# A vision-transformer layer on 8 cores: the convolution's running sum kept in PSUM, a shorter softplus series, full-row expert passes, and new lists of steps

## The chip, the cores and the metric

The kernel runs on all 8 cores of one Trainium2 chip. Each core takes 16 of the 128 images, and the cores exchange nothing. The metric is the device time of the slowest core in microseconds (us). Where runs are compared, each number is the median of several.

A core has five engines with a queue of instructions each, all worked off in order: TensorE (PE: matrix products, with a weight load PEld ahead of each product), VectorE (DVE), ScalarE (ACT), GpSimd (POOL) and SyncE (SP, which issues the DMAs here). They wait for one another by semaphores alone. TensorE writes its products to PSUM, of which the kernel uses eight banks; VectorE and ScalarE read and write PSUM, and in this kernel GpSimd works on SBUF only.

## The reference

What is computed, for each image of 196 tokens and 192 channels:

```
h = patches @ tok_W.T + tok_b + pos                       # 16x16 patches, 768 values each
h = h + attn(layernorm(h))                                # a Mamba-2 block
h = h + ffn(layernorm(h))                                 # a shared expert and 3 routed ones, top 2

attn(x):  xn = layernorm(x) * ln_w + ln_b
  z, xBC, dt = split(xn @ in_proj_w)                      # 384, 512, 6 columns
  xBC = silu(causal_conv1d(xBC, conv_w, conv_b))          # 4 taps along the tokens, per channel
  dt  = softplus(dt + dt_bias)                            # 6 heads
  y   = selective_scan(x, dt, -exp(A_log), B, C) + x * D
  y   = rmsnorm(y * silu(z)) * rms_w @ out_proj_w
  x + (y * sigmoid(xn @ gate_w + gate_b)) @ out_w + out_b
expert(x) = (silu(x @ gw) * (x @ uw)) @ dw                # 192 -> 384 -> 192, 4 experts
```

All inputs are float32. The convolution adds, for each channel, four shifted copies of its input, each times a weight of the channel, and a bias.

## The kernel before, in words

A core works on 8 groups of two images (392 tokens). Float32 products are made of float16 parts: a high part and what is left (names `_hi`, `_lo`), in three products for each.

The work on a group is cut into some 100 named **steps**, such as `x0` (a projection), `conv0`, `soft3`, `f5` (tile 5 of the 12 expert tiles), `d01` (a down product). A step can have instructions on several engines; each engine takes its own in the order of one common list. `ORDER` is the list of one turn. In a turn the steps of four stages run mixed: embedding, projections, convolution and softplus of group t (FRONT), the scan and the output projection of group t-1 (BACK), the experts and the store of group t-2 (LATE). `PROLOGUE` and `EPILOGUE` spell out the order of the first and the last turns (`step@group`). No program chooses anything at run time: a list that puts a step too early lets its engine wait.

**The three mix banks.** All matrix products but the experts' go to three PSUM banks in turn, in the order of the list (`BANK`, `MIX_BANKS`). The unit three places on uses the same bank, and TensorE waits for the semaphore that the bank is emptied. The experts have two banks for the gate, two for the up product, and one for the down product.

**Projection and convolution** (`project_x`, `convolve`, `tanh_conv`, `silu`; units `x0`, `x1`, `x2`, `bc`). TensorE projects into a mix bank. ScalarE copies it with a bias to `xpad` in SBUF (L646) and thereby empties the bank; then it writes tap 0 plus bias to `conv` in SBUF (L651). VectorE adds taps 1 to 3 in place in `conv` (L1014, three instructions, each waiting for the one before). ScalarE makes the `tanh` of it (L695), VectorE the SiLU (L1034).

**Softplus** (`soft0` to `soft13`): small VectorE instructions on 98 x 24 values, a series of eight terms (1, 1/3, ... 1/15) after an `exp` of ScalarE. The steps of the chain stand apart in the list, with other steps between them.

**Expert tile** (`f0` to `f11`): TensorE makes a gate and an up product, four full-row passes each (L1543 to L1546), and then one 64-row pass for each (L1548, L1549): the low weights of the last 64 channels of gate and of up lie in the two halves of one tensor, `gub_lo`. ScalarE makes the `tanh` of the gate (L767), VectorE multiplies it twice (L1218, L1227), ScalarE and GpSimd split the result (L775, L577), and `d` steps multiply it down (L1566 to L1568) into the one down bank, from which VectorE adds to `acc` (L1241). `t2a`, `t2b` transpose the experts' input; ScalarE copies it out of the bank (L608, L635).

**DMAs on SyncE**: the next group's patches at `embed1`, the result at `store`, and at `keep` seven moves of the residual rows into `acc` (L455), after the store of the group before. `d00` waits for these moves.

## Time and profile before

| | us |
|---|---|
| median of 3 runs | 570.76 (570.04 to 572.63) |
| the profiled execution | 571.32 |
| its span on the slowest core (core 4) | 569.3 |
| spans of all cores | 566.2 to 569.3 |
| PE, DVE, ACT, POOL busy | 505.8, 487.0, 357.8, 299.4 |

The span runs from the first to the last instruction of a core; about 2 us of the execution lie around it. Busy time is what an engine spends in instructions that compute; waits don't count in it, but an instruction that has begun and stands still does. Times in the rows are counted from the start of the span.

### The profile page before, as it was taken

Reading aid. Unit: us, or ns where it says so; the run is one execution under the profiler, and the core shown is the slowest. Engines: PE = TensorE matmul, PEld = TensorE weight load, DVE = VectorE, ACT = ScalarE, POOL = GpSimd, SP = SyncE. Lnnn points to the kernel's source line nnn. Section 1 sums busy time; section 2 is a strip of 40 time slices with the busy share of each in tenths; the row PEclk is TensorE's granted clock in tenths of the full one; section 3 lists DMA queues with packets and bytes.
Section 4 is the critical chain, followed back from the end, with each engine's and each line's share of the span. In section 5 each row is a group of like instructions: output and inputs, shape, how many; then the busy total and the mean of one; then the engine's idle time right before and its main releaser. Section 6 shows DMA issues by size and latency. Waiting matters only on the chain. (4 is left out here: it accounts for less than half of the span.)

```text
span 569.3 us, 12628 instructions; the slowest of 8 cores (566.2 to 569.3 us)
## 1 busy us (share of the span) xinstructions
PE 505.8 (89%) x4437; PEld 357.7 (63%) x4437; DVE 487.0 (86%) x1249; ACT 357.8 (63%) x909; POOL 299.4 (53%) x348
## 2 busy tenths in 40 slices
PE   1967488799899999999999999999999999999985
PEld 1945354655568666866667666866686667666654
DVE  3879888879698999989998999899999999977653
ACT  2167477469564975777585876587567757755331
POOL 8657255324952685338733784276534654483432
PEclk9859668979899999999999999999999999999999
DMA  8664020000001200030002100120000000100000
GB/s 243 194 170 139 1 86 0 23 1 2 2 1 37 93 1 2 12 116 3 1 1 80 50 1 2 38 93 1 2 22 22 2 2 1 43 2 1 32 13 24
DMA packets 9734, 22.20 MB, mean 39 GB/s; under 512 B 1382, under 2 KB 4582, under 8 KB 9672
## 3 DMA queue, kind: packets, MB, share of 16 engines
q1 hardware_dynamic: 9672, 21.41, 12.1%
q8 instruction: 35, 0.57, 0.4%
q14 instruction: 27, 0.22, 0.1%
...
## 5 line engine op out<-in xcount | busy, mean ns | idle before, releaser
L575 POOL TENSOR_TENSOR resth_lo<-fh,resth_hi 128x8 f16<-128x8 f32 x96 | 28.6, 297 | 118.2 <-ACT fh_hi L775 118.0
L577 POOL TENSOR_TENSOR fh_lo<-fh,fh_hi 128x384 f16<-128x384 f32 x96 | 88.9, 926 | 0.0
L1014 DVE SCALAR_TENSOR_TENSOR conv<-xpad,cols,conv 128x392 f32<-128x392 f32 x96 | 82.9, 866 | 2.3
L767 ACT ACTIVATE ft<-gate 128x392 f32<-128x392 f32 x96 | 47.2, 492 | 55.6 <-PE gate L1548 53.9
L1566 PE MATMUL down<-down_hi,fh_hi 128*128 128x192 f16 x288 | 71.4, 248 | 9.4 <-DVE acc L1241 8.8
L1218 DVE SCALAR_TENSOR_TENSOR ft<-ft,gate 128x392 f32<-128x392 f32 x96 | 53.5, 557 | 23.0 <-ACT ft L767 22.6
L1568 PE MATMUL down<-down_hi,fh_lo 128*128 128x192 f16 x288 | 70.9, 246 | 0.0
L1567 PE MATMUL down<-down_lo,fh_hi 128*128 128x192 f16 x288 | 70.9, 246 | 0.0
L1227 DVE TENSOR_TENSOR fh<-ft,up 128x392 f32<-128x392 f32 x96 | 52.6, 548 | 0.5
L775 ACT ACTIVATE fh_hi<-fh 128x384 f16<-128x384 f32 x96 | 49.3, 514 | 0.0
L1324 PE MATMUL mix<-tok_hi,pat_hi 128*98 128x192 f16 x192 | 36.1, 254 | 14.8 <-ACT pat_hi L603 11.8
L744 ACT ACTIVATE decay<-mix,ncum 98x196 f32<-98x196 f32 x96 | 40.9, 426 | 10.8 <-DVE wgt L1075 8.8
L695 ACT ACTIVATE convt<-conv 128x392 f32<-128x392 f32 x32 | 16.9, 529 | 45.0 <-DVE conv L1014 45.0
L1075 DVE SCALAR_TENSOR_TENSOR wgt<-decay,gm 98x588 f32<-98x588 f32 x48 | 42.2, 885 | 1.4 <-ACT decay L745 1.3
L517 POOL TENSOR_TENSOR pat_lo<-patches,pat_hi 128x1176 f16<-128x1176 f32 x15 | 38.2, 2562 | 5.0 <-ACT pat_hi L603 4.8
L1566 PEld LDWEIGHTS down<-down_hi,fh_hi 128*128 128x128 f16 x288 | 28.0, 97 | 20.1 <-DVE acc L1241 11.0
...
L1324 PE MATMUL mix<-tok_lo,pat_hi 128*98 128x192 f16 x192 | 36.0, 253 | 0.0
L1324 PEld LDWEIGHTS mix<-tok_hi,pat_hi 128*98 128x98 f16 x192 | 24.7, 129 | 15.5 <-issue 15.5
L1241 DVE SCALAR_TENSOR_TENSOR acc<-down,comb,acc 128x192 f32<-128x192 f32 (+1 forms) x75 | 28.4, 407 | 6.3 <-PE down L1568 6.2
...
L551 POOL TENSOR_TENSOR y_lo<-y,y_hi 128x392 f16<-128x392 f32 x24 | 28.1, 1182 | 9.8 <-ACT y_hi L754 9.8
...
## 6 DMA issues: line engine op xcount, KB each, us to landing
...
```

The costliest lines, as they stand in the source:

```text
L577: gp.tensor_tensor(fh_lo[:, e % 2, k, :], fh[:, (t - 1) % 2, 0:MAIN], fh_hi[:, e % 2, k, :], ALU.subtract).then_inc(flo_ready.sem, 1)
L744: A(decay[:, h % 2, s, 0:TOKENS], ps[0:H, t0:t0 + TOKENS], ACT.Exp, bias=ncum[:, 2 * s, h:h + 1])
L767: A(ft[:, t % 2, :], gate_ps[t % 2][:, 0:T], ACT.Tanh, scale=0.5).then_inc(ft_ready.sem, 1)
L775: A(fh_hi[:, e % 2, k, :], fh[:, (t - 1) % 2, 0:MAIN], ACT.Copy).then_inc(fhi_ready.sem, 1)
L1014: ins = V.scalar_tensor_tensor(out, xpad[:, k, :, tap:tap + TOKENS], col["conv_w"][:, TAPS * k + tap:TAPS * k + tap + 1], out, ALU.mult, A ...
L1075: V.scalar_tensor_tensor(wgt[:, h, :, :].rearrange("p s n -> p (s n)"), decay[:, h % 2, :, :].rearrange("p s n -> p (s n)"), 1.0, gm[:, :, ...
L1218: V.scalar_tensor_tensor(ft[:, t % 2, :], ft[:, t % 2, :], 1.0, gate_ps[t % 2][:, 0:T], ALU.add, ALU.mult).then_inc(fg_ready.sem, 1)
L1227: V.tensor_tensor(fh[:, t % 2, :], ft[:, t % 2, :], up_ps[t % 2][:, 0:T], ALU.mult).then_inc(fh_ready.sem, 1)
L1324: M(out, hi[:, k, j * H:(j + 1) * H], w[:, k * MODEL:(k + 1) * MODEL], start=first, stop=False, skip_group_check=True)
L1566: M(out, hi, down_hi[:, w], start=(k == 0), stop=False, skip_group_check=True)
L1567: M(out, hi, down_lo[:, w], start=False, stop=False, skip_group_check=True)
L1568: ins = M(out, lo, down_hi[:, w], start=False, stop=(k == NF - 1), skip_group_check=True)
```

## The change

It has four parts and new lists.

1. **The running sum of the convolution stays in PSUM.** ScalarE's copy to `xpad` no longer empties the mix bank. Tap 0 goes back into the same bank, VectorE's taps 1 and 2 work in place there, and tap 3 reads the bank and writes `conv` in SBUF. This last instruction empties the bank. `conv_ready` goes; the wait for `silu` moves from ScalarE to VectorE.
2. **Softplus has 12 steps, not 14**: six terms with fitted coefficients.
3. **Full-row expert passes**: the two 64-row passes become two of 128 rows, against inputs whose other half is zero (`fb_gate`, new, and `fb_up`). The gate's passes all come before the up passes. ScalarE makes one more copy per group (`fb_gate`), and GpSimd fills the zero halves once.
4. **Waits**: every projection waits for the halves of `ta` and `tb` (before, only `x0` and `dt`); in the first groups GpSimd waits for its own patch subtraction and its own `base` before it goes on.
5. `ORDER`, `PROLOGUE` and `EPILOGUE` are rewritten. In a turn `conv0` now follows `x0` by three places, and `x1` stands behind `y2`; in the last turns `d31@6`, `store@6` and `keep@7` stand further ahead of `d00@7`, and `d20@7` stands ahead of `f11@7`.

```diff
 ORDER = """
...
-    comb6 w1 cb2 comb7 f3 xt3 ta w2 split h3 tb f4 y0 cb3 h4 f5 dt soft0 w3 cb4 soft1 h5 cb5 w4 f6 x0 w5 comb8
-    soft2 x1 s0 d00 conv0 y1 y2 comb9 h6 soft3 comb10 f7 s1 d01 s2 soft4 store z0 x2 conv1 h7 soft5 silu0
-    soft6 sz0 soft7 f8 d10 ob h8 soft8 soft9 oa gate soft10 glow f9 d11 h9 ss conv2 ow0 ow1 f10 norm2 ga
-    soft11 z1 h10 f11 soft12 gb xn2 soft13 silu1 h11 f12 d20 cum z2 sz1 d21 t2a keep silu2 t2b bc sz2 base d30
-    cpart conv3 route d31 silu3
...
+    h2 tb w1 comb5 cb2 f3 w2 h3 cb3 f4 store cb4 w3 comb6 dt comb7 w4 h4 split f5 soft0 h5 cb5 y0 soft1 f6
+    keep x0 w5 comb8 conv0 s0 soft2 d00 soft3 h6 soft4 y1 y2 x1 soft5 comb9 d01 f7 s1 s2 comb10 conv1 z0 h7
+    soft6 silu0 soft7 d10 f8 soft8 soft9 ob sz0 oa gate d11 h8 x2 glow f9 ss conv2 h9 soft10 ow0 soft11 f10
+    ow1 z1 h10 norm2 ga f11 h11 gb f12 xn2 d20 cum z2 silu1 d21 t2a sz1 t2b d30 cpart silu2 bc sz2 route conv3
+    base d31 silu3
...
-    xn2@7 h10@6 f11@6 d20@6 t2a@7 t2b@7 h11@6 f12@6 d21@6 f0@7 h0@7 f1@7 route@7 comb0@7 h1@7 comb1@7 f2@7
-    comb2@7 h2@7 d30@6 comb3@7 f3@7 d31@6 h3@7 comb4@7 f4@7 h4@7 comb5@7 f5@7 h5@7 d00@7 f6@7 comb6@7 h6@7
-    comb7@7 f7@7 h7@7 comb8@7 d01@7 comb9@7 comb10@7 f8@7 h8@7 d10@7 f9@7 h9@7 f10@7 d11@7 h10@7 f11@7 h11@7
-    d20@7 d21@7 d30@7 d31@7 f12@7
...
+    t2b@7 store@6 h11@6 d20@6 route@7 f12@6 f0@7 comb0@7 d21@6 keep@7 comb1@7 h0@7 comb2@7 f1@7 d30@6 comb3@7
+    h1@7 f2@7 d31@6 h2@7 store@7 comb4@7 f3@7 h3@7 f4@7 comb5@7 h4@7 f5@7 h5@7 f6@7 comb6@7 comb7@7 d00@7 h6@7
+    comb8@7 f7@7 d01@7 h7@7 f8@7 comb9@7 comb10@7 h8@7 d10@7 f9@7 d11@7 h9@7 f10@7 h10@7 d20@7 f11@7 h11@7
+    d21@7 d30@7 d31@7 f12@7
...
-SOFT_STEPS, COMB_STEPS = 14, 11
+SOFT_STEPS, COMB_STEPS = 12, 11
+ATANH = (0.9999999999045033, 0.3333333951321292, 0.19999355623646145, 0.14310103700071852, 0.10699280287362169, 0.12196953940444993)
...
-            for upper_rows in (w1b_lo[KB:128, :], rb_lo[KB:128, :], bs[STATE:128, :], cs[STATE:128, :]):
+            for upper_rows in (w1b_lo[KB:128, :], rb_lo[KB:128, :], bs[STATE:128, :], cs[STATE:128, :], fb_gate[KB:128, :]):
                 gp.memset(upper_rows, 0.0).then_inc(s_const, 1)
+            gp.memset(fb_up[0:KB, :], 0.0).then_inc(s_const, 1)
...
+                if 0 < g < BACK + 2:
+                    pool.wait_ge(patch_lo.sem, patch_lo.at(g + 1, 0))
...
+                if g < BACK + 1:
+                    pool.wait_ge(base_ready.sem, base_ready.at(g, 1))
...
+                A(fb_gate[0:KB, :], mix("t2b", g)[0:KB, 0:T], ACT.Copy)
...
-                  ACT.Identity, bias=pbias[:, n:n + 1], scale=1.0 / WSCALE).then_inc(emptied.sem(u, g), 1)
-                act.wait_ge(emptied.sem(u, g), emptied.at(u, g))
-                if silu_ready.any(g, k + 1 - 4):
-                    act.wait_ge(silu_ready.sem, silu_ready.at(g, k + 1 - 4))
-                A(conv[:, k, :, :], xpad[:, k, :, 0:TOKENS], ACT.Identity, bias=col["conv_b"][:, k:k + 1],
+                  ACT.Identity, bias=pbias[:, n:n + 1], scale=1.0 / WSCALE).then_inc(xpad_ready.sem, 1)
+                act.wait_ge(xpad_ready.sem, xpad_ready.at(g, k + 1))
+                A(mix(u, g)[:, 0:T].rearrange("p (s t) -> p s t", s=SEQS), xpad[:, k, :, 0:TOKENS], ACT.Identity, bias=col["conv_b"][:, k:k + 1],
                   scale=col["conv_w"][:, TAPS * k:TAPS * k + 1]).then_inc(tap0_ready.sem, 1)
...
-                elif n < 11:
-                    V.scalar_tensor_tensor(p, p, 1.0 / (23 - 2 * n), s2, ALU.add, ALU.mult).then_inc(dve_soft.mark(), 1)
+                elif n < 9:
+                    V.scalar_tensor_tensor(p, p, ATANH[9 - n], s2, ALU.add, ALU.mult).then_inc(dve_soft.mark(), 1)
...
-                dve.wait_ge(emptied.sem(u, g), emptied.at(u, g))
                 dve.wait_ge(tap0_ready.sem, tap0_ready.at(g, k + 1))
-                out = conv[:, k, :, :]
+                if silu_ready.any(g, k + 1 - 4):
+                    dve.wait_ge(silu_ready.sem, silu_ready.at(g, k + 1 - 4))
+                taps = mix(u, g)[:, 0:T].rearrange("p (s t) -> p s t", s=SEQS)
                 for tap in range(1, TAPS):
-                    ins = V.scalar_tensor_tensor(out, xpad[:, k, :, tap:tap + TOKENS], col["conv_w"][:, TAPS * k + tap:TAPS * k + tap + 1], out, ALU.mult,
-                                                 ALU.add)
+                    last = tap == TAPS - 1
+                    ins = V.scalar_tensor_tensor(conv[:, k, :, :] if last else taps, xpad[:, k, :, tap:tap + TOKENS],
+                                                 col["conv_w"][:, TAPS * k + tap:TAPS * k + tap + 1], taps, ALU.mult, ALU.add)
+                    if last:
+                        ins.then_inc(emptied.sem(u, g), 1)
...
             def project(g, u):
-                if u == "x0":
-                    x_ready(g, u)
+                x_ready(g, u)
...
-                for w in range(2):
+                for w, (hi_rows, full_sem) in enumerate(((fb_gate, gate_full.sem), (fb_up, up_full.sem))):
                     M(out[w], gua_hi[w][:, cols], fa_hi[:, :], start=True, stop=False, skip_group_check=True)
                     M(out[w], gua_lo[w][:, cols], fa_hi[:, :], start=False, stop=False, skip_group_check=True)
                     M(out[w], gua_hi[w][:, cols], fa_lo[:, :], start=False, stop=False, skip_group_check=True)
                     M(out[w], gub_hi[w][:, cols], fb_hl[:, :], start=False, stop=False, skip_group_check=True)
-                M(out[0], gub_lo[0:KB, cols], fb_hl[0:KB, :], start=False, stop=True, skip_group_check=True).then_inc(gate_full.sem, 1)
-                M(out[1], gub_lo[KB:128, cols], fb_up[KB:128, :], start=False, stop=True, skip_group_check=True).then_inc(up_full.sem, 1)
+                    M(out[w], gub_lo[:, cols], hi_rows[:, :], start=False, stop=True, skip_group_check=True).then_inc(full_sem, 1)
```

## Rows read from the trace of the kernel before

**Rows 1.** The page, part 1: busy us, share of the span, instructions.

```profile
PE 505.8 (89%) x4437; PEld 357.7 (63%) x4437; DVE 487.0 (86%) x1249; ACT 357.8 (63%) x909; POOL 299.4 (53%) x348
```

**Rows 2.** Stretches: from:to, length, busy us of engines (instructions), granted clock, DMA share, GB/s.

```profile
21.80:182.10 160.30, 130.74 (x1055) 93.18 (x1055) 134.12 (x334) 98.80 (x230) 79.39 (x69) 0.84 0.16 48
182.10:484.00 301.90, 291.86 (x2680) 207.30 (x2678) 283.67 (x757) 214.00 (x558) 167.24 (x193) 1.00 0.08 26
484.00:569.30 85.30, 74.60 (x636) 48.97 (x633) 56.95 (x146) 38.72 (x116) 36.50 (x58) 0.99 0.06 19
...
267.10:327.90 60.80, 58.78 (x551) 42.09 (x546) 57.23 (x153) 43.30 (x113) 34.56 (x40) 1.00 0.09 31
```

**Rows 3.** Line 1014: min/median/max ns, first and last start; then its busy us by stretch.

```profile
L1014 DVE SCALAR_TENSOR_TENSOR conv<-xpad,cols,conv x96: 609/627/2165, 46.3 to 481.4; 128x392 f32<-128x392 f32 x96
...
21.80:182.00 160.20, 31.77 (x36) 0.84 0.16 47
...
182.00:484.00 302.00, 51.15 (x60) 1.00 0.08 26
```

**Rows 4.** Timeline of VectorE and GpSimd at one `conv3`: start us, us, engine, line.

```profile
297.71 3.37 DVE L1014 SCALAR_TENSOR_TENSOR conv<-xpad,cols,conv 128x392 f32<-128x392 f32 x3
...
298.59 2.07 POOL L531 TENSOR_TENSOR base<-base,rowc 98x768 f32<-98x768 f32 x1 [4.97 <-ACT base L668]
```

**Rows 5.** VectorE lines with one PSUM operand: min/median/max ns, first and last start us.

```profile
L1218 DVE SCALAR_TENSOR_TENSOR ft<-ft,gate x96: 543/561/565, 119.5 to 557.0; 128x392 f32<-128x392 f32 x96
...
L1095 DVE SCALAR_TENSOR_TENSOR y<-xs,dhalf,mix x24: 609/617/624, 80.3 to 501.3; 128x392 f32<-128x392 f32 x24
```

**Rows 6.** Groups of ScalarE's instructions: busy us, mean ns, idle us before them.

```profile
L651 ACT ACTIVATE conv<-xpad,cols 128x392 f32<-128x392 f32 x32 | 22.8, 714 | 1.1
...
L635 ACT ACTIVATE fb_up<-mix 64x392 f16<-64x392 f32 x8 | 3.9, 488 | 0.2
```

**Rows 7.** The group of the softplus series on VectorE, in the same view.

```profile
L973 DVE SCALAR_TENSOR_TENSOR sp<-sp 98x24 f32<-98x24 f32 x48 | 16.4, 342 | 0.4
```

**Rows 8.** Timeline of TensorE at the end of one expert tile.

```profile
252.28 0.33 PE L1544 MATMUL up<-fa_hi,wua_lo 128*128 128x392 f16 x1
...
252.61 0.33 PE L1546 MATMUL up<-fb_hl,wub_hi 128*128 128x392 f16 x1
...
252.88 0.34 PE L1549 MATMUL up<-fb_up,wgub_lo 64*128 64x392 f16 x1
253.14 0.31 PE L1430 MATMUL mix<-ident,xs 128*98 128x128 f32 x1
```

**Rows 9.** Timeline of GpSimd's last fills, and of VectorE ahead of its first embedding sum.

```profile
11.29 0.42 POOL L503 MEMSET cs<- 64x392 f32 x1
...
20.18 1.66 DVE L852 CAST identb<-ident 128x128 bf16<-128x128 f32 x1
```

**Rows 10.** Timeline of `x0` of group 4: TensorE, ScalarE, VectorE's last tap, TensorE's next work.

```profile
262.86 0.33 PE L1299 MATMUL mix<-xb_hl,w1b_lo 128*128 128x392 f16 x1
...
265.61 0.61 ACT L646 ACTIVATE xpad<-mix,pbias 128x392 f32<-128x392 f32 x1
...
268.58 0.63 DVE L1014 SCALAR_TENSOR_TENSOR conv<-xpad,cols,conv 128x392 f32<-128x392 f32 x1
...
263.86 0.25 PE L1566 MATMUL down<-down_hi,fh_hi 128*128 128x192 f16 x1
...
267.72 0.34 PE L1543 MATMUL gate<-fa_hi,wga_hi 128*128 128x392 f16 x1
```

**Rows 11.** The chain that ended last, between the last store but one and `d00@7`.

```profile
535.03 2.10 DMA out<-acc
...
542.05 1.78 DMA acc<-h
```

**Rows 12.** Timeline of VectorE at `d00@7`; in brackets the idle time before it.

```profile
543.93 0.62 DVE L1241 SCALAR_TENSOR_TENSOR acc<-down,acc 128x192 f32<-128x192 f32 x2 [4.50 <-DMA acc<-h]
```

**Rows 13.** Timeline of TensorE in the tail: the first of three such waits.

```profile
558.83 0.26 PE L1566 MATMUL down<-down_hi,fh_hi 128*128 128x192 f16 x1 [0.84 <-DVE acc L1241]
```

More of the change, by code:

```diff
@@ L135 @@
-    ow1@1 z2@2 soft11@2 norm2@1 z1@2 soft12@2 h10@0 f11@0 soft13@2 xn2@1 h11@0 d20@0 sz1@2 cum@2 f12@0 ga@2
-    d21@0 t2a@1 silu0@2 t2b@1 base@2 silu1@2 sz2@2 cpart@2 d30@0 silu2@2 keep@1 gb@2 route@1 d31@0 conv3@2
-    silu3@2
+    piece0@0 wproj@0 piece1@0 embed0@0 embed1@0 piece2@0 norm1@0 bias@0 xn1@0 wout@0 piece3@0 ta@0 piece4@0
+    tb@0 piece5@0 dt@0 soft0@0 piece6@0 x0@0 soft1@0 split@1 soft2@0 soft3@0 x1@0 x2@0 soft4@0 soft5@0
+    piece7@0 soft6@0 z0@0 conv0@0 soft7@0 conv1@0 conv2@0 soft8@0 piece8@0 silu0@0 soft9@0 sz0@0 soft10@0
@@ new lines @@
+    piece9@0 base@0 bc@0 embed0@1 conv3@0 silu1@0 embed1@1 soft11@0 z1@0 silu2@0 piece10@0 silu3@0 xt0@0 g1@0
+    xt1@0 g0@0 cum@0 ga@0 z2@0 cpart@0 cb0@0 cb1@0 norm1@1 w0@0 cb2@0 xn1@1 w1@0 split@2 xt2@0 w2@0 gb@0 xt3@0
+    sz1@0 keep@0 y0@0 ta@1 tb@1 cb4@0 dt@1 s0@0 soft0@1 cb3@0 soft1@1 z0@1 soft2@1 z1@1 soft3@1 w3@0 w4@0
+    cb5@0 soft4@1 sz2@0 soft5@1 y1@0 w5@0 y2@0 x0@1 soft6@1 s1@0 s2@0 x1@1 x2@1 soft7@1 oa@0 conv0@1 conv1@1
+    soft8@1 soft9@1 soft10@1 conv2@1 ob@0 gate@0 soft11@1 glow@0 ss@0 silu0@1 z2@1 ow0@0 ow1@0 silu1@1 ga@1
@@ new lines @@
+    silu2@1 bc@1 base@1 norm2@0 conv3@1 xt0@1 embed0@2 xt2@1 xt3@1 xt1@1 xn2@0 silu3@1 cum@1 embed1@2 cpart@1
+    sz0@1 g0@1 cb0@1 store@0 t2a@0 norm1@2 t2b@0 g1@1 w0@1 gb@1 cb1@1 f0@0 cb2@1 cb3@1 w1@1 route@0 h0@0 w2@1
+    xn1@2 y0@1 f1@0 h1@0 ta@2 comb0@0 cb4@1 comb1@0 w3@1 s0@1 tb@2 f2@0 h2@0 f3@0 dt@2 cb5@1 comb2@0 sz1@1
+    comb3@0 w4@1 x0@2 comb4@0 w5@1 soft0@2 h3@0 f4@0 comb5@0 soft1@2 h4@0 z0@2 conv0@2 y1@1 comb6@0 d00@0 f5@0
+    comb7@0 comb8@0 comb9@0 h5@0 x1@2 s1@1 sz2@1 sz0@2 f6@0 y2@1 h6@0 soft2@2 f7@0 s2@1 split@3 soft3@2
@@ L138 @@
+    soft4@2 soft5@2 soft6@2 comb10@0 d01@0 conv1@2 h7@0 f8@0 x2@2 d10@0 oa@1 conv2@2 gate@1 d11@0 ob@1 h8@0
+    soft7@2 f9@0 glow@1 h9@0 z2@2 ga@2 soft8@2 ss@1 ow0@1 keep@1 soft9@2 ow1@1 f10@0 norm2@1 h10@0 f11@0
+    soft10@2 z1@2 f12@0 h11@0 d20@0 xn2@1 soft11@2 sz1@2 silu0@2 d21@0 cum@2 gb@2 t2a@1 t2b@1 d30@0 sz2@2
+    silu1@2 silu2@2 cpart@2 bc@2 conv3@2 route@1 d31@0 base@2 silu3@2
 """.split()
 EPILOGUE = """
[L140 removed]
```

55 lines of the change are left out of this document (20 added, 35 removed).

## The prediction

> **What bounds the kernel now.** I read the page first: TensorE and VectorE are busy 89% and 86% of the span, ScalarE and GpSimd 63% and 53% [rows 1]. An average over stages says little, so the second view is the table by stretch [rows 2]. The cuts are taken where the embedding's sum of a group begins (group 3's at 182.1 us), which opens a turn. There are three stages. The **start** (21.8 to 182.1) fills the pipeline of groups: TensorE is busy 130.7 of 160.3 us at a granted clock of 0.84, VectorE 134.1. The **five steady turns** (182.1 to 484.0) last some 60.4 us each; in the one shown, 60.80 long, TensorE is busy 58.78 and VectorE 57.23. Here both are full: relieve one and the other is next, 2 us later. The **end** (484.0 to 569.3) drains the last two groups: TensorE has 74.6 of 85.3 us, VectorE only 57.0.
>
> The third view is the instructions of the convolution's line [rows 3, 4]. A tap takes 609 ns at best, 627 in the median and 2165 at worst. The timeline shows what a long one is: three taps take 3.37 us together because GpSimd's `base` addition runs from 298.59 to 300.66; the last tap ends at 301.08, 0.42 us behind it. So a tap that reads two SBUF tensors waits for a GpSimd instruction that was there first. VectorE instructions with one PSUM operand don't: 96 of them lie between 543 and 565 ns, and 24 of the tap's own form (SBUF times a column scalar, plus PSUM) between 609 and 624, though GpSimd works all through both [rows 5].
>
> **The change, part by part.**
>
> *Taps in PSUM.* All three taps of a unit then have one SBUF and one PSUM input. No row shows VectorE writing to PSUM; the nearest is the same form writing to SBUF, median 617 ns [rows 5], which I take. In the start 36 taps hold 31.77 us and would hold 36 x 0.617 = 22.2, 9.6 less; in the turns 60 hold 51.15 and would hold 37.0, 14.1 less, 2.8 a turn [rows 3]. Bounds for one tap: 561 ns (no cost of the scalar) and 714 (tap 0 on ScalarE, the slowest pass over 392 columns near it [rows 6]); over 96 taps that is -5 to +9 us of VectorE time.
> The first product moves to PSUM on ScalarE at the same count, and I cost it at nothing: ScalarE is busy 43.3 us of that turn [rows 2].
>
> The Trainium skill (VectorE: DVE Perf Modes, the section on the trn2 errata) gives a PSUM source 120 fixed cycles against 58 for SBUF, which speaks against this part. By it a tap grows by 62 cycles, an estimated 65 ns, 6 us over 96; the rows have 617 against 627 and don't agree.
>
> *Softplus.* Two steps of a group go, 16 in all, of a line whose mean is 342 ns [rows 7]: 5.5 us of VectorE time, 0.7 a turn, 2 in the start. They are links of a chain, but other steps are written between all its links.
>
> *Full-row passes.* The last two passes of an expert tile now read 64 rows each, and run at the same time: the pair starts 0.27 us behind the eighth pass, the next work 0.26 behind the pair, and two full passes ahead of them take 0.33 [rows 8]. So a tile costs 7 x 0.166 + 0.27 + 0.26 = 1.69 now, and 10 x 0.166 = 1.66 after: 0.03 less, 0.4 a turn, 3 us in all. The two gaps of 0.1 us pay for the pair's overlap. Bounds: 1.66, and 1.86 if both gaps stay. In addition the gate's bank is complete after five passes instead of nine, 0.7 us sooner for `tanh`, which counts only where ScalarE waits. The price is a ScalarE copy of 0.49 us per group [rows 6] ahead of the last half of the experts' input: hidden in the turns, on the path once at the end (+0.4).
>
> The Trainium skill (TensorE: Matmul & The Clock Gate, Part 3 on packing small matmuls) says that matmuls on different row groups run side by side, starting about 4 ns apart, so unpacking costs a pass. By that alone the change would add 0.166 us per tile, 2 a turn. The rows show the overlap, and the two gaps beside it.
>
> *Two more fills.* They take some 0.4 us each by the fill of the same width [rows 9], ahead of GpSimd's first subtraction. The first use of the result has cover: VectorE is held until 21.84 by a cast that GpSimd delays. +0.3 taken, 0 to 0.8 bounds. The waits added behind the patch subtraction and behind `base` hold GpSimd's queue in the start only, for results of its own: nothing.
>
> *Bank held to the last tap.* This is the new wait. Now ScalarE empties the bank with its first pass; after, the unit three places on waits in TensorE's queue, with all that is behind it, for VectorE's last tap. By today's order: `x0`'s last pass starts at 262.86, ScalarE comes to it at 265.61, and the last tap ends at 269.21, 6.2 us after the projection [rows 10]. In the new list TensorE has `d00`, `y1`, `y2` between `x0` and `x1`, which need that bank: these take 3.9 us today (263.86 to 267.72) [rows 10]. So `x1` would stall for 2.3 us if the tap were as late as today. But the new list puts `conv0` three places behind `x0` instead of seven, and the taps of this unit are 0.16 shorter. I take 0.5 us of stall a turn; the bounds are 0 and 2.3, and the same once more behind `bc`, where `route`, `d31` and `embed0` lie between.
>
> *Lists.* What they do to the rest can't be read off one by one. Two places of the end can. Now the seven moves of `keep@7` wait for `store@6`, which starts at 535.03; the last of them lands at 543.83 [rows 11], and `d00@7` stands still for it on VectorE for 4.5 us [rows 12]. In the new list four expert tiles lie between these two steps, not two: 3.4 us more cover. And `d20@7` moves ahead of the last tile, which takes one of the three waits of a down product for the sum before it off the tail, 0.84 us of TensorE's time [rows 13]. VectorE's wait is only partly TensorE's, so I take 3 us of these 4.2.
>
> The other waits change their place, not their time: every projection now waits for the halves of `ta` and `tb`, which `dt` ahead of it has waited for.
>
> **Sum.** *Turns:* VectorE needs 57.2 - 2.8 - 0.7 = 53.7, so TensorE bounds: 58.8 - 0.4 = 58.4, against 60.8. With 0.5 of stall and 0.4 of waits that remain, 59.3: 1.5 less, 7.5 over five. *Start:* 9.6 + 2 of VectorE's 134 go, where it is busy 84% of the time; a GpSimd instruction that no tap meets will hold up the next VectorE instruction with two SBUF inputs, so I take half, 5.5. *End:* 3 - 0.4. *Fills:* +0.3. Together -15.3 from the profiled execution's 571.3 (span 569.3 and 2.0 around it): 556.0. The median of the runs shown is 0.6 lower, so **555.5**.
>
> **Rivals.**
> *All relief lands* (0.18): TensorE runs the turns at 58.0, the start gives all of its 11.6 and the end 5: -14 - 11.6 - 5 = -30.6, 540. For it: VectorE's slack of 3.6 us a turn grows to 4.7 even at 58.4. Against: TensorE's waits shorter than a matmul's tail don't show in its busy time.
> *TensorE was the bound anyway* (0.14): its waits stay at today's 2 us a turn, and only the tile's 0.4 is gained: -2, start -4, end -2, so 563.
> *The gaps stay* (0.05): if the 0.1 us around the pair come from the change of bank and not from the rows, a tile costs 1.86, 2 us a turn more: 555.5 + 10 + 2 at the end = 567.5. The rule of the Trainium skill on packing, named above, would give that.
> *The bank hold* (0.13, slower): the taps end as late as today at both tight places. 2 x 2.3 us a turn make 58.4 + 4.6 = 63.0, 2.2 more than now; five turns +11, the start, where three projections in a row hold all three banks, gains nothing, the end -2.6: 571.3 + 8.4 - 0.6 = 579. It decides once the taps end over 6 us behind the projection at `x0` and `bc`; over 2.4 us of stall a turn the turns lose.
> That VectorE writes PSUM slower than it does SBUF (714 ns) only adds up to 9 us to VectorE, which has 4 us of slack a turn: it stays inside the forecast's case.
>
> **How the numbers follow.** The forecast (0.50) covers 547 to 562. 0.5% is about what a measurement of this kernel can tell from no change, 568 to 573.6. Faster: the forecast, full relief, 0.12 of the second rival and 0.02 of the third, 0.82. Same: 0.02 of the second, 0.03 of the third and 0.02 of the fourth, 0.07. Slower: the rest of the fourth, 0.11. The range of 8 in 10 leaves out that 0.11 above and half of the full relief below: 540 to 571.
>
> **What would show it.** Taps all near 617 ns, none over 0.7 us, while GpSimd's time stays. The tile's ten passes 0.166 apart, the first ending its bank 0.7 us sooner. Turns of 59.3 us with TensorE over 98% busy and VectorE near 54 us. If the turns stay at 60.8 with VectorE idle for 6 us, a wait of TensorE is the cause: `x1` or `embed1` behind a tap. What would make the prediction wrong is a gain that sits in the start and not in the turns, or a wait that the new lists make where I saw none.

## The result, and the profile after

The changed kernel takes **568.34 us** (median of 20 runs, 566.81 to 570.63), the kernel before 571.9 beside it: a ratio of 0.9945, 95% interval 0.9931 to 0.9958. The forecast was 555.5. The sign is right, but of 15.3 us only about 3 came. In the runs `e3_base_later`, `e7_before_tap_less` and `v1_split_first` below, the cores of one die (cores 0 to 3, or 4 to 7) ran at a lower granted clock than the others in part of the turns: their turns are read from the other die, and ratios, as well as the change's time on the last chip, leave such executions out.

Page, part 1, of the kernel after (answers to [rows 1]):

```profile
PE 504.9 (89%) x4437; PEld 376.2 (66%) x4437; DVE 469.7 (83%) x1233; ACT 361.2 (63%) x917; POOL 283.6 (50%) x350
```

VectorE lost 17 us of busy time, and the time 3. The view of cores of the kernel after shows where to look first:

```profile
core 0: 562.2 us, clock 0.967
...
core 4: 560.9 us, clock 0.960
...
core 7: 568.8 us, clock 0.954
```

Six cores end within 1.6 us of each other, the slowest 6 us behind them. Before, all eight ended between 566.2 and 569.3. The metric is the slowest core, so here are the stretches (columns as in [rows 2]) of a typical core, 0, and then of core 7:

```profile
22.20:175.40 153.20, 128.48 (x1081) 95.67 (x1080) 118.59 (x333) 100.14 (x234) 77.05 (x69) 0.88 0.17 49
175.40:480.90 305.50, 292.16 (x2680) 218.00 (x2679) 285.65 (x753) 218.13 (x570) 155.53 (x195) 1.00 0.09 27
480.90:562.20 81.30, 70.87 (x619) 50.96 (x617) 52.00 (x137) 35.61 (x107) 36.28 (x58) 1.00 0.05 15
297.60:358.70 61.10, 58.68 (x545) 44.11 (x544) 57.13 (x152) 43.65 (x113) 32.01 (x39) 1.00 0.10 31
...
23.00:181.30 158.30, 132.67 (x1064) 98.61 (x1064) 119.94 (x333) 100.46 (x234) 76.49 (x69) 0.84 0.16 48
```

Of the 6.6 us that core 7 is behind core 0, 5.1 arise in the start, where its granted clock is 0.84 against 0.88 and TensorE is busy for 132.7 us against 128.5; from there on it runs nearly as core 0 does. That the clock alone is the cause is not shown: core 4 has 0.85 there and takes 151.8 us. Set side by side, as medians over the eight cores of each profiled run, with the embedding's sum of a group as the mark:

| stretch | before | after | measured | forecast |
|---|---|---|---|---|
| to the sum of group 3 | 180.4 | 175.3 | -5.1 | -5.2 |
| four turns | 242.9 | 244.4 | +1.5 | -6.0 |
| fifth turn and end | 143.8 | 142.6 | -1.2 | -4.1 |

The number for the start came as forecast. The turns didn't: each takes 61.1 us on every core, to a tenth, and took 60.2 to 61.2 before (medians over the cores, turn by turn). That is the miss. A smaller part lies between typical and slowest core: over 17 later runs of before and 20 of after the median core went from 567.6 to 563.4, the slowest core (its median) from 569.2 to 566.6, so 1.6 of 4.2 us don't reach the metric.

The taps themselves did what was forecast. Line 1025 of the kernel after (duration min/median/max ns, answers to [rows 3]):

```profile
L1025 DVE SCALAR_TENSOR_TENSOR mix<-xpad,cols,mix x64: 612/630/631, 42.5 to 480.9; 128x392 f32<-128x392 f32 x64
L1025 DVE SCALAR_TENSOR_TENSOR conv<-xpad,cols,mix x32: 623/623/623, 43.8 to 481.5; 128x392 f32<-128x392 f32 x32
```

No tap of this core takes over 631 ns, where one took 2165. Yet VectorE is busy for 57.13 us of a turn, as before [rows 2]. What took the place of the taps shows in the groups of VectorE over the same four turns of core 0, before and then after (count | busy us, mean ns | idle before). Before, 180.8 to 422.4 us:

```profile
L1014 DVE SCALAR_TENSOR_TENSOR conv<-xpad,cols,conv 128x392 f32<-128x392 f32 x48 | 43.0, 896 | 1.1
L1075 DVE SCALAR_TENSOR_TENSOR wgt<-decay,gm 98x588 f32<-98x588 f32 x24 | 20.3, 844 | 0.0
...
L973 DVE SCALAR_TENSOR_TENSOR sp<-sp 98x24 f32<-98x24 f32 x24 | 6.2, 260 | 0.1
...
L996 DVE CAST cpt<-csum 98x24 bf16<-98x24 f32 x4 | 0.7, 184 | 0.1
...
L975 DVE SCALAR_TENSOR_TENSOR sp<-sp 98x24 f32<-98x24 f32 x4 | 0.7, 175 | 0.0
...
L930 DVE SCALAR_TENSOR_TENSOR small<-small,roots 98x8 f32<-98x8 f32 x4 | 0.6, 161 | 0.0
...
L1195 DVE TENSOR_TENSOR rs<-rs 128x3 f32<-128x3 f32 x4 | 0.6, 154 | 0.0
```

After, 175.4 to 419.8 us, the same steps:

```profile
L1087 DVE SCALAR_TENSOR_TENSOR wgt<-decay,gm 98x588 f32<-98x588 f32 x24 | 23.7, 989 | 0.1
L1025 DVE SCALAR_TENSOR_TENSOR mix<-xpad,cols,mix 128x392 f32<-128x392 f32 x32 | 20.0, 626 | 0.6
L1025 DVE SCALAR_TENSOR_TENSOR conv<-xpad,cols,mix 128x392 f32<-128x392 f32 x16 | 10.0, 623 | 0.6
...
L1207 DVE TENSOR_TENSOR rs<-rs 128x3 f32<-128x3 f32 x4 | 6.9, 1713 | 0.1
...
L982 DVE SCALAR_TENSOR_TENSOR sp<-sp 98x24 f32<-98x24 f32 x16 | 6.4, 397 | 0.0
...
L984 DVE SCALAR_TENSOR_TENSOR sp<-sp 98x24 f32<-98x24 f32 x4 | 3.8, 948 | 0.1
...
L1005 DVE CAST cpt<-csum 98x24 bf16<-98x24 f32 x4 | 2.6, 652 | 0.1
...
L939 DVE SCALAR_TENSOR_TENSOR small<-small,roots 98x8 f32<-98x8 f32 x4 | 2.0, 506 | 0.0
```

The taps gave 43.0 - 30.0 = 13.0 us. The router's instruction took 6.3 more, the decay weights 3.4, one softplus step 3.1, a cast 1.9, a product of the norm 1.4. Others gave back less, another router step 2.0 at most. Eight of the series' steps are gone from the line that had 24, and the 16 that are left hold 6.4 us where the 24 held 6.2. The timeline of core 0 shows why an instruction over three elements takes 1.7 us: VectorE's two long ones, and GpSimd's passes beside one of them.

```profile
357.02 1.72 DVE L1207 TENSOR_TENSOR rs<-rs 128x3 f32<-128x3 f32 x1
...
310.13 1.47 DVE L1087 SCALAR_TENSOR_TENSOR wgt<-decay,gm 98x588 f32<-98x588 f32 x1
...
310.07 0.92 POOL L586 TENSOR_TENSOR fh_lo<-fh,fh_hi 128x384 f16<-128x384 f32 x1
```

The pass started at 310.07 and ended at 310.99; the weights' instruction, issued 0.06 us behind its start, took 0.72 us more than its best 0.75. The addition to `base`, which lay on a tap in [rows 4], now lies on the router's `rs` (356.91 to 358.72). So GpSimd's passes are the same; they meet other instructions. Whether the freed taps or the new lists brought that about, the first two experiments tell.

### The profile page after: what moved, and what is told of

Same layout as the page of the kernel before. It is cut to its first block, busy times and chain, and to the rows that moved or that the text cites. A ratio compares the mean times of both kernels' runs of the same rounds, so it can differ in the third digit from the quotient of the medians.

```text
span 568.8 us, 12667 instructions; the slowest of 8 cores (560.9 to 568.8 us)
## 1 busy us (share of the span) xinstructions
PE 504.9 (89%) x4437; PEld 376.2 (66%) x4437; DVE 469.7 (83%) x1233; ACT 361.2 (63%) x917; POOL 283.6 (50%) x350
## 4 chain that ended last, share of the span: by engine, by line
PE 44%; DVE 30%; ACT 10%; issue 8%; POOL 3%; DMA 3%; SPq 1%; DVEq 0%; ACTq 0%; POOLq 0%
DVE wgt L1087 4%; DVE mix L1025 3%; PE down L1575 3%; DVE fh L1239 3%; PE down L1577 3%; PE down L1576 3%; PE mix L1489 2%; DVE ft L1230 2%; PE mix L1336 2%; DMA patches<-in_patches 2%; DVE xdt L1075 2%; DVE stats L911 2%; ACT pat_hi L612 2%; DVE conv L1025 2%; PE mix L1307 1%
## 5 line engine op out<-in xcount | busy, mean ns | idle before, releaser
L584 POOL TENSOR_TENSOR resth_lo<-fh,resth_hi 128x8 f16<-128x8 f32 x96 | 25.3, 264 | 98.7 <-ACT fh_hi L784 98.0
L1336 PE MATMUL mix<-tok_hi,pat_hi 128*98 128x192 f16 x192 | 37.4, 259 | 14.5 <-ACT pat_hi L612 13.6
L537 POOL TENSOR_TENSOR base<-base,rowc 98x768 f32<-98x768 f32 x8 | 14.5, 1813 | 67.3 <-ACT base L676 67.2
L1087 DVE SCALAR_TENSOR_TENSOR wgt<-decay,gm 98x588 f32<-98x588 f32 x48 | 44.2, 922 | 2.8 <-ACT decay L754 2.5
L1025 DVE SCALAR_TENSOR_TENSOR mix<-xpad,cols,mix 128x392 f32<-128x392 f32 x64 | 40.1, 626 | 3.4 <-ACT mix L659 2.1
L520 POOL TENSOR_TENSOR pat_lo<-patches,pat_hi 128x1176 f16<-128x1176 f32 x15 | 36.0, 2421 | 8.6 <-ACT pat_hi L612 8.5
L1575 PEld LDWEIGHTS down<-down_hi,fh_hi 128*128 128x128 f16 x288 | 28.1, 98 | 14.8 <-DVE acc L1253 5.8
L1336 PE MATMUL mix<-tok_lo,pat_hi 128*98 128x192 f16 x192 | 37.2, 259 | 0.0
L1336 PEld LDWEIGHTS mix<-tok_hi,pat_hi 128*98 128x98 f16 x192 | 25.5, 133 | 14.8 <-issue 14.8
L783 ACT ACTIVATE resth_hi<-fh 128x8 f16<-128x8 f32 x96 | 20.1, 210 | 23.7 <-DVE fh L1239 18.8
L1554 PE MATMUL gate<-fa_hi,wga_hi 128*128 128x392 f16 x96 | 31.9, 333 | 3.1 <-DVE fh L1239 3.1
```

The costliest lines, as they stand in the source:

```text
L1025: ins = V.scalar_tensor_tensor(conv[:, k, :, :] if last else taps, xpad[:, k, :, tap:tap + TOKENS], col["conv_w"][:, TAPS * k + tap:TAPS * ...
L1087: V.scalar_tensor_tensor(wgt[:, h, :, :].rearrange("p s n -> p (s n)"), decay[:, h % 2, :, :].rearrange("p s n -> p (s n)"), 1.0, gm[:, :, ...
L1336: M(out, hi[:, k, j * H:(j + 1) * H], w[:, k * MODEL:(k + 1) * MODEL], start=first, stop=False, skip_group_check=True)
L1575: M(out, hi, down_hi[:, w], start=(k == 0), stop=False, skip_group_check=True)
```

## The experiments

Turns below are from one sum of the embedding to the next. One window row of a turn stands for each kernel that a verdict rests on; its busy times are in the order PE, PEld, DVE, ACT, POOL.

### Lists and code, one without the other

```diff
 # e1_old_turn: the change, with the turn's list of before
-    comb0 comb1 comb2 comb3 embed0 embed1 cb0 norm1 f0 ...
+    comb0 comb1 embed0 comb2 embed1 comb3 norm1 f0 cb0 ... f9 d11 h9 conv2 ss ow0 ...
```

> The changed kernel with the steady turn's list of before (the two dropped softplus steps taken out, and the third convolution step put ahead of the sum of squares, without which the held bank would never come free); prologue and epilogue stay those of the change. If the new list is what keeps the turn at 61.1 us, the code's three savings show here: 59 to 59.5 us a turn, 558 to 562 us in all. If the code itself keeps it (the held bank, waits of VectorE behind GpSimd that only fall on other instructions), the turn stays at 60.5 to 62 us and the time at 566 to 572.

633.08 us, ratio 1.1068 (1.1042 to 1.1093): far worse than either case. Turns of 70 to 75 us. TensorE's waits in one of 71.7 (us in total, times, longest):

```profile
PE mix L1500 <- DVE conv L1025: 2.9, 1, 2.9
PE mix L1466 <- DVE conv L1025: 2.7, 1, 2.7
PE mix L1307 <- DVE conv L1025: 2.5, 1, 2.5
PE mix L1336 <- DVE conv L1025: 1.0, 1, 1.0
```

Here is the held bank at its full price, 9.1 us of waits for last taps. The new list holds it to 1.2 us in two turns of core 0. Rewriting the list was no extra; the code can't do with the old one. VectorE is busy for 56.15 us of that turn, 0.7 to 0.8 less than before, and the router's instruction is short again in most of its eight places:

```profile
L1207 DVE TENSOR_TENSOR rs<-rs x8: 148/152/880, 127.2 to 578.7; 128x3 f32<-128x3 f32 x7, 128x4 f32<-128x4 f32 x1
```

```diff
 # e2_lists_alone: before, with the change's three lists
-    comb0 comb1 embed0 comb2 embed1 comb3 norm1 f0 ...
+    comb0 comb1 comb2 comb3 embed0 embed1 cb0 ... soft11 soft12 soft13 ...
+                    pool.wait_ge(patch_lo.sem, patch_lo.at(g + 1, 0))
+                    pool.wait_ge(base_ready.sem, base_ready.at(g, 1))
```

> The kernel before with the three lists of the change (the two longer softplus steps put behind the last one) and the two GpSimd waits on itself that these lists need; taps in SBUF, half-row passes and the 14-step series stay. If the lists carry the start's gain and the turn's length by themselves: start as short as in the change (about 5 us gained on the typical core), turn 61 to 62 us, 567 to 571 us in all. If the start's gain comes from the cheaper taps and series, the start is 3 to 5 us longer than the change's and the time is 572 to 578.

607.69 us, 1.0623 (1.0600 to 1.0646): turns of 64.7, the start 17 us longer than before, both worse than any case expected. The lists alone don't give the start's gain. VectorE is busy 60.99 us of such a turn, 4 more than before. Its taps and the router's instruction, in the four turns of core 0 and in the whole run:

```profile
L1017 DVE SCALAR_TENSOR_TENSOR conv<-xpad,cols,conv 128x392 f32<-128x392 f32 x48 | 41.8, 871 | 2.8 <-ACT conv L654 1.6
...
L1198 DVE TENSOR_TENSOR rs<-rs x8: 153/1710/1821, 147.3 to 568.2; 128x3 f32<-128x3 f32 x7, 128x4 f32<-128x4 f32 x1
```

The taps still wait as before (871 ns each, 896 before), and the router's instruction takes 1.71 us already: the new lists put GpSimd's addition there, not the freed taps. With these lists the code then lowers VectorE from 60.99 to 57.13 us, by 3.9, about the 3.5 of the forecast; the lists had raised it by 4. (A few tenths of the 4 can come from where this run places the two extra softplus steps.)

### Which engine sets the turn

```diff
 # e6_pass_less: no tenth pass
-                    M(out[w], gub_hi[w][:, cols], fb_hl[:, :], start=False, stop=False, ...)
-                    M(out[w], gub_lo[:, cols], hi_rows[:, :], start=False, stop=True, ...).then_inc(full_sem, 1)
+                    M(out[w], gub_hi[w][:, cols], fb_hl[:, :], start=False, stop=True, ...).then_inc(full_sem, 1)
```

> The changed kernel with the tenth pass of each expert product left out (the low part of the weights' upper rows is missing from the result): 24 matmuls of 0.166 us a turn, 4.0 us of TensorE's 58.7. If TensorE sets the turn: 57 to 57.5 us, 546 to 550 us in all. If VectorE sets it: 60.5 to 61, 564 to 567 us. If the two take turns on one chain, each for a part of it: 59 to 60, 557 to 562 us.

567.78 us, 0.9873 (0.9833 to 0.9912). A turn:

```profile
237.20:298.30 61.10, 55.46 (x522) 41.69 (x521) 57.53 (x151) 43.60 (x113) 32.00 (x39) 1.00 0.10 31
```

TensorE does 3.2 us less, the turn stays at 61.1; what was gained lies in the end (140.1 against 142.6). TensorE doesn't set the changed kernel's turn, and the forecast's floor of 58.4 never came into play.

```diff
 # e5_tap_less: the change; e7_before_tap_less: the kernel before
-                for tap in range(1, TAPS):
+                for tap in (1, 3):
```

> The changed kernel with one of the three VectorE taps of each convolution left out (the third tap of four is missing from the result). VectorE loses four instructions of 0.62 us a turn, 2.5 us of the 57.0 us that it is occupied in 61.1. If VectorE sets the turn: 58.5 to 59 us, 552 to 556 us in all. If TensorE sets it, or waits that the list fixes: 60.6 to 61.1, 564 to 567 us.

572.89 us, 0.9981 (0.9960 to 1.0003). With 2.5 us of VectorE's work gone the turn is longer, 62.0, and VectorE is busy for only 0.3 us less:

```profile
234.90:296.90 62.00, 59.17 (x548) 43.92 (x545) 56.82 (x148) 43.95 (x113) 32.56 (x40) 1.00 0.09 31
```

The timeline of the next turn, VectorE and GpSimd, has a product over four elements that took 0.16 us:

```profile
344.11 2.07 DVE L1168 SCALAR_TENSOR_TENSOR small<-small,roots 98x4 f32<-98x4 f32 x1
...
344.05 0.20 POOL L584 TENSOR_TENSOR resth_lo<-fh,resth_hi 128x8 f16<-128x8 f32 x1
344.21 0.92 POOL L586 TENSOR_TENSOR fh_lo<-fh,fh_hi 128x384 f16<-128x384 f32 x1
345.09 0.21 POOL L584 TENSOR_TENSOR resth_lo<-fh,resth_hi 128x8 f16<-128x8 f32 x1
345.25 0.92 POOL L586 TENSOR_TENSOR fh_lo<-fh,fh_hi 128x384 f16<-128x384 f32 x1
```

It stands behind two tiles' subtractions one after the other. This case shows how such waits come about: with the list unchanged, work taken from VectorE moves everything behind it, and the waits form anew.

> The kernel before with one of the three VectorE taps of each convolution left out (the third tap is missing from the result), lists and passes as before: VectorE loses four instructions of 0.86 us on average, 3.4 us a turn, about what the forecast took for the whole relief (3.5 us). The forecast's step: turn 60.6 down to 59.1 to 59.3. If the relief is given back as waits behind GpSimd on other instructions: 60.3 to 60.6. If VectorE alone sets the turn: 57.2 to 57.8.

566.63 us against 574.18 of the kernel before beside it. Turns of 60.1:

```profile
231.40:291.50 60.10, 58.80 (x548) 42.09 (x546) 54.95 (x150) 43.38 (x112) 33.85 (x39) 1.00 0.09 32
```

Of 3.4 us of taps, VectorE's busy time fell by 1.9. Three of the four turns are shorter by 0.6 to 1.1, the first (58.8) by 1.4. In two turns VectorE waits 4.1 us for TensorE's embedding, where the kernel before has 1.8:

```profile
DVE h L895 <- PE mix L1330: 4.1, 2, 2.1
```

So part of the relief became a wait for TensorE. The start gave most of what came: 172.7 against 180.4.

```diff
 # e11_before_pass_less: before, without the half-row pair
-                M(out[0], gub_lo[0:KB, cols], fb_hl[0:KB, :], start=False, stop=True, ...)
-                M(out[1], gub_lo[KB:128, cols], fb_up[KB:128, :], start=False, stop=True, ...)
```

> The kernel before without the last, half-row pair of passes of each expert product (the low part of the weights' upper rows is missing from the result): some 0.36 us of TensorE a tile, 4.3 us a turn. The forecast took TensorE for the bound of the turn of before, with VectorE 2 us behind: turn 58.8 to 59.2, 557 to 562 us in all. If VectorE sets it: 60.3 to 60.6, 565 to 569 us, what is gained lying in the start and the end.

565.47 us, 0.9874 (0.9853 to 0.9896). A turn of core 1; the medians of the four are 59.1 to 59.6:

```profile
240.30:299.50 59.20, 55.19 (x523) 41.97 (x522) 56.34 (x153) 42.77 (x112) 35.06 (x39) 1.00 0.10 32
```

So in the kernel *before* TensorE did count: 3.4 us less of it shorten the four turns by 1.1 to 1.8 each. Relief of either engine shortens that turn by a part, so the forecast read it rightly as held by both. In the changed one relief of TensorE alone does nothing.

### The waits behind GpSimd

```diff
 # e3_base_later
                 pool.wait_ge(normed.sem, normed.at(g, 1))
+                if BACK < g < GROUPS - 1:
+                    pool.wait_ge(emptied.sem("embed0", g + 1), emptied.at("embed0", g + 1))
                 gp.tensor_tensor(base[:, :, :], ...)
```

> The changed kernel; in four steady turns GpSimd's addition to the residual base (1.81 us) also waits until VectorE has done the next group's first embedding sum, so it no longer lies beside the router's small instruction (1.72 us where it lies beside it, 0.15 to 0.6 otherwise). If the waits of VectorE behind GpSimd, moved from the taps to other instructions, set the turn: that instruction at 0.2 to 0.6 us, turn 59.7 to 60.1, 562 to 564 us in all. If another chain lies just behind: instruction short, turn 60.8 to 61.1, 567 to 568.5. If the addition falls on another VectorE instruction instead, the sum of such waits stays near 7 us a turn and so does the turn.

570.05 us, 0.9942 (0.9911 to 0.9973); the turn is 60.5 on cores 0 to 3. The router's instruction, line 1209 here, on core 0:

```profile
L1209 DVE TENSOR_TENSOR rs<-rs x8: 154/164/878, 132.0 to 525.4; 128x3 f32<-128x3 f32 x7, 128x4 f32<-128x4 f32 x1
```

The addition now lies beside what follows the embedding's first sum (0.57 us). VectorE is busy 55.69 us of a turn, 1.4 less, and the turn is 0.6 shorter: less than the 1.0 to 1.4 expected, and the chain that ended last now passes through TensorE's embedding. VectorE waits for it 0.85 us a turn, which the changed kernel doesn't:

```profile
DVE h L906 <- PE mix L1344: 1.7, 2, 0.8
```

```diff
 # e8_no_low_pass; e10_both_less leaves out the tenth pass of e6 as well
                     gp.tensor_tensor(resth_lo[...], ..., ALU.subtract)
-                    gp.tensor_tensor(fh_lo[:, e % 2, k, :], ..., ALU.subtract).then_inc(flo_ready.sem, 1)
+                    # flo_ready is counted up by the line above
```

> The changed kernel without GpSimd's 12 large subtractions a turn that make the low half of the experts' hidden rows (0.92 us each, two operands in SBUF); that low half is set to zero once, so the down products lack it. VectorE's waits behind these passes were some 3 of its 7 us a turn. If the waits of VectorE behind GpSimd are what holds the turn at 61.1: VectorE occupied 54 to 54.5 us instead of 57.1 and a turn of 59 to 59.5, 555 to 558 us in all. If waits only move to other passes: VectorE 56 to 57, turn 60.5 to 61.1, 563 to 567.

563.64 us, 0.9834 (0.9785 to 0.9884). A turn:

```profile
239.10:298.90 59.80, 58.20 (x546) 44.03 (x545) 54.71 (x152) 43.66 (x113) 21.36 (x27) 1.00 0.10 31
```

Not one instruction of VectorE's own was taken out, and it is busy for 2.4 us less; the turn is 1.3 shorter. This is near what the forecast had assumed, 53.7 us of VectorE and 59.3 of turn, brought about by taking the passes away. That GpSimd's result merely came sooner is no rival: TensorE's waits in the changed kernel's turns are all for VectorE.

> The same without the tenth pass of each expert product as well (4.0 us of TensorE a turn; both omissions change the result). If, with the waits gone, TensorE's 58.7 us are the next bound (the forecast's floor): turn 1 to 2 us below the run without the low passes, 57 to 58. If VectorE with its hand-overs still sets it: the same turn as that run within 0.2 us.

555.38 us, 0.9688 (0.9638 to 0.9738). Again a turn:

```profile
233.40:293.10 59.70, 55.53 (x522) 41.64 (x520) 54.71 (x152) 43.53 (x113) 21.69 (x28) 1.00 0.10 32
```

Within 0.1 us of the run before it: with TensorE at 55.5 VectorE and its hand-overs still set the turn. The 8 us are the end's (135.7 against 139.9) and the start's.

### The bank hold and the passes alone

```diff
 # e9_one_in_sbuf
-                taps = mix(u, g)[:, 0:T].rearrange(...)
+                taps = mix(u, g)[:, 0:T].rearrange(...) if k else conv[:, 0, :, :]
+                # tap 0 of x0 into conv, its bank emptied by ScalarE's copy
```

> The changed kernel with the first of the four convolutions back on a running sum in SBUF, so that its projection's bank comes free after ScalarE's copy, some 4 us sooner; the other three stay in the bank. If the held bank costs what the forecast took (0.5 us a turn, TensorE waiting at the second convolved projection): that wait of 0.6 us goes, turn 60.5 to 60.7, 565 us in all. If VectorE sets the turn and TensorE's wait lies beside it: turn 61.1 or, where GpSimd's pass now meets these taps, 61.3 to 62.

580.11 us, 1.0126 (1.0065 to 1.0188); turns of 62.3. TensorE's wait at `x1` is gone. But VectorE's three taps of that unit take 3.11 us instead of 1.9 (one row for the three):

```profile
330.25 3.11 DVE L1040 SCALAR_TENSOR_TENSOR conv<-xpad,cols,conv 128x392 f32<-128x392 f32 x3
```

The turn grows by just that 1.2. The hold's 0.6 us of TensorE lay beside the path; taps in PSUM are worth 1.2 a turn for one unit of four in this list. The larger part of the added time lies in the start: 184.4 us to the sum of group 3, against 175.3.

```diff
 # e4_half_rows: pair of half-row passes back, no copy
-                A(fb_gate[0:KB, :], mix("t2b", g)[0:KB, 0:T], ACT.Copy)
```

> The changed kernel with the half-row pair of passes of before put back and ScalarE's extra copy of the upper rows taken out. If the chain over the split of the normed rows (ScalarE's three copies, 0.49 us each, ahead of VectorE's subtraction) sets the turn: turn 60.6, 566 us in all. If TensorE sets it (1.69 us a tile instead of 1.66, 13 tiles): turn 61.5, 570 us. If neither: 61.1 and 568.

571.84 us, 1.0001 (0.9977 to 1.0024); turns of 60.9. Fifth turn and end are 1.0 to 1.7 us longer than the change's on three cores, whose mean clock (0.963 to 0.967) is like the change's, and up to 5 on the others; the start is 2 us longer in the median. In the turn the new passes cost 0.2 us: they shorten a tile where TensorE isn't the bound and lengthen a chain by one copy. The chain of waits of the kernel after, core 0, has it (start us, us):

```profile
348.74 0.49 ACT fb_up L644
349.25 0.49 ACT fb_gate L645
349.80 0.39 ACT fb_hl L617
```

In the end the passes seem to pay; 26 tiles at 0.03 us would be 0.8 of that, the rest wasn't traced.

### A version that follows

```diff
 # v1_split_first = e3_base_later and:
-                A(fb_up[KB:128, :], mix("t2b", g)[0:KB, 0:T], ACT.Copy)
-                A(fb_gate[0:KB, :], mix("t2b", g)[0:KB, 0:T], ACT.Copy)
                 A(restb_hl[0:KB, rest_of(g)], mix("t2b", g)[0:KB, MAIN:T], ACT.Copy)
                 hi_a(g, "t2b", fb_hl[0:KB, :], hi2_ready)
+                act.wait_ge(hi2_ready.sem, hi2_ready.at(g, 2))
+                A(fb_gate[0:KB, :], fb_hl[0:KB, :], ACT.Copy)
+                A(fb_up[KB:128, :], fb_hl[0:KB, :], ACT.Copy).then_inc(rows_copied.sem, 1)
```

> The changed kernel with two edits: GpSimd's residual addition waits for the next embedding sum, as in e3_base_later, and ScalarE makes the half-precision copy that VectorE waits for first, then the two copies of the upper rows from that copy (in SBUF), for which TensorE's first expert tile waits. VectorE's wait of 0.81 us ahead of the split of the upper rows should go, and the router's product with it comes 0.9 us sooner. If that chain sets the turn of 60.5 us: 59.5 to 59.8, 558 to 562 us in all. If another chain lies beside it: 60.3 to 60.5, 563 to 566 us. Slower, if the two copies now hold up ScalarE ahead of a later step: 61 to 61.5.

570.39 us against 574.18, with turns of 60.2. On another chip, with the changed kernel beside it:

> The kernel of v1_split_first on another chip: its turn took 60.2 us on the die whose clock stayed up and 61.3 on the other. If the shorter turn lands in the time of the slowest core: 562 to 565 us. If it stands against a lower granted clock on some die here too: 567 to 571.

> The changed kernel itself, for comparison on the same chip: turn 61.1 us, 566.5 to 570 us in all.

The change 568.21 us (0.9938, 0.9911 to 0.9964), this version **561.41** (0.9820, 0.9800 to 0.9839). The turn is 60.2; the second edit adds 0.3 to the 0.6 of the first, as VectorE's 0.81 us ahead of the split go and 0.6 for ScalarE's first tap come.

```diff
 # v3_pass_later = v1_split_first and:
                     pool.wait_ge(fhi_ready.sem, fhi_ready.at(g, t))
+                    if t == 3 and 0 < g < GROUPS - BACK - 1:
+                        pool.wait_ge(wgt_ready.sem, wgt_ready.at(g + 1, 3))
```

> The kernel of v1_split_first in which GpSimd's subtraction for the third expert tile also waits, in the steady turns, for VectorE's third decay-weight product, so that it lies beside the product with a PSUM operand that follows. That decay-weight instruction took 1.47 us, 0.75 without GpSimd. If VectorE's waits behind GpSimd set the turn: 0.7 us off it, 59.5, 3 us less than v1 in all. If another chain lies beside it, or the pass falls on a later VectorE instruction: 60.0 to 60.3.

**560.37 us**, 0.9794 (0.9776 to 0.9812), 7.8 us below the change on the same chip. VectorE's weights, the product behind them, and GpSimd's first instruction of the pass:

```profile
304.96 0.77 DVE L1093 SCALAR_TENSOR_TENSOR wgt<-decay,gm 98x588 f32<-98x588 f32 x1
305.65 0.55 DVE L1245 TENSOR_TENSOR fh<-ft,up 128x392 f32<-128x392 f32 x1
...
305.87 0.20 POOL L589 TENSOR_TENSOR resth_lo<-fh,resth_hi 128x8 f16<-128x8 f32 x1 [2.79 <-DVE wgt L1093]
```

The long one of 1.47 us is gone and the turn is 59.7, 0.5 shorter for 0.7 of wait; 0.1 of it came back on the next weights (0.87).

```diff
 # v2_split_late = v1_split_first and, in the turn's list:
-    split f5 soft0
+    f5 split soft0
```

> The kernel of v1_split_first with the split of the next patches put one place later in the turn's list (behind the sixth expert tile, not ahead of it), so that ScalarE's 1.75 us of copies no longer stand ahead of the tile's tanh, for which VectorE waits 0.88 us a turn. If VectorE with its waits sets the turn: 59.3 to 59.8, 555 to 560 us in all on cores whose clock stays up. If GpSimd's large subtraction, which also comes later, then falls on other VectorE instructions: 60.2 to 61.

582.56 us, 1.0166 (1.0113 to 1.0219): turns of 64.8. VectorE's longest wait in two turns:

```profile
DVE sp L976 <- ACT sp L744: 4.9, 2, 2.5
```

`split` now stands right ahead of `soft0`, so ScalarE's 1.75 us of copies hold up the exponential that the series waits for. Neither theory had named that. One place in the list costs 4.6 us a turn: 2.5 are this wait, 1.4 are more busy time of VectorE (57.22 us), and the rest wasn't traced.

## Why the prediction was wrong, step by step

**The step that failed** is the first of the sum: "VectorE needs 57.2 - 2.8 - 0.7 = 53.7, so TensorE bounds". VectorE kept its 57.1 us. The 2.8 was time that taps spent behind GpSimd, and it was taken as removed when the taps were. The term missing from the sum is the one for the lists: the forecast said that what they do can't be read off, and put them at nothing in the turns. The two experiments on lists and code measure it. With the old code, the new lists raise VectorE from 57 to 61.0 us a turn; with the new lists, the code lowers it from 61.0 to 57.1. So in these lists the code's relief has the forecast's size, and the lists had cost as much. In the old list the same code takes off only 0.7 to 0.8. The parts don't add up, because GpSimd's passes, some 32 us of them a turn beside VectorE, are still to be done, and each part of the change shifts which instructions with two SBUF inputs they meet.

The table puts the runs side by side; the third column is VectorE's busy time with its waits behind GpSimd, the last what is left of the turn.

| kernel | turn | DVE | PE | turn less DVE |
|---|---|---|---|---|
| before | 60.3 | 56.85 | 58.57 | 3.5 |
| `e2_lists_alone` | 64.7 | 60.99 | 59.32 | 3.7 |
| `e7_before_tap_less` | 60.1 | 54.95 | 58.80 | 5.2 |
| `e11_before_pass_less` | 59.2 | 56.34 | 55.19 | 2.9 |
| the change | 61.1 | 57.13 | 58.68 | 4.0 |
| `e5_tap_less` | 62.0 | 56.82 | 59.17 | 5.2 |
| `e6_pass_less` | 61.1 | 57.53 | 55.46 | 3.6 |
| `e3_base_later` | 60.5 | 55.69 | 58.52 | 4.8 |
| `v1_again` | 60.2 | 55.78 | 58.34 | 4.4 |
| `v3_pass_later` | 59.7 | 55.45 | 58.26 | 4.2 |
| `e8_no_low_pass` | 59.8 | 54.71 | 58.20 | 5.1 |
| `e10_both_less` | 59.7 | 54.71 | 55.53 | 5.0 |
| `e9_one_in_sbuf` | 62.3 | 58.33 | 58.95 | 4.0 |
| `v2_split_late` | 64.7 | 57.22 | 60.05 | 7.5 |

In most variants of the changed kernel the turn follows VectorE, and TensorE's column can fall by 3 us without a trace. `e5_tap_less` and `v2_split_late` don't fit: there the waits of VectorE itself grew. Of the change's 4.0 us, 2.6 are VectorE's own waits for tanh, for the split of the upper rows, for a down product and for the convolution's tanh; the rest are gaps under 0.12 us between its instructions. That the remainder grows as VectorE gets shorter is traced in part: these waits are 3.7 us in `e8_no_low_pass`, with 0.6 more for the experts' `tanh`, and in `e3_base_later` the wait for the embedding is new. A shorter VectorE waits longer for ScalarE and TensorE; it is not one chain.

The forecast had the mechanism in hand. For the start it says that a GpSimd instruction which no tap meets will hold up the next one with two SBUF inputs, and takes half. In the turns it took nothing off. It also named the sign of its failure, "a gain that sits in the start and not in the turns". The result came out the other way round: in the start VectorE's busy time fell by 14.8 us on core 0 (133.4 to 118.6 by the same cuts), more than the 11.6 forecast, and in the turns by nothing. That the start's -5.1 us agrees with the forecast is therefore partly luck: the lists alone make it 17 us longer, the code takes 22 off, and neither figure was in the sum.

The Trainium skill (SBUF — State Buffer, "Who interferes with whom") states the rule that both halves follow: a VectorE instruction with two SBUF inputs contends with a GpSimd instruction that reads SBUF, one with at most one SBUF input doesn't, unless it runs in a 2-port mode. The rows agree, 96 taps between 612 and 631 ns beside a three-element instruction of 1713. By it a relief lasts where the passes then meet instructions that they can't block.

The other steps, in order:
- **Taps at 617 ns**: 623 to 631. Right, and far from the bounds.
- **Lists, nothing in the turns**: VectorE +4 us a turn by `e2_lists_alone`. This is the missing term.
- **Softplus, 0.7 a turn**: nothing in the series' own line. The steps left over took the waits on.
- **Full-row passes, 0.4 a turn**: the tile is 1.66 us where nothing waits, as forecast, but the turn isn't TensorE's; against the pair it is 0.2 longer. The forecast called ScalarE's copy hidden in the turns; it is on the chain (`e4_half_rows`).
- **Bank hold, 0.5 a turn**: 0.6 measured at `x1`, beside the path (`e9_one_in_sbuf`, `e6_pass_less`). The rival's price is real with another list (`e1_old_turn`).
- **End, -2.6**: the wait of `d00@7` for the stores is 3.4 us on core 7 [rows 12: 4.5], so 1.1 of the 3.4 us of cover came; fifth turn and end together -1.2. A term mis-sized.
- **Fills, +0.3**: the first embedding sum comes 0.8 us later on the median core (0.5 in `e12_change_again`), at the upper bound.
- **Start, -5.5**: -5.1 with the fills, on the typical core. That the slowest core would be another, 6 us behind it, was in no step.

The rival "TensorE was the bound anyway" falls as well, by `e6_pass_less`, and "the gaps stay" by the tile's 1.66 us, though their 563 and 567.5 lie nearer to the result than the forecast. That the result is inside the stated 540 to 571 is luck too: no case that was priced there took place.
